# Eight layers on one core: 64- and 65-row products given 128 contracted rows

## The chip, the core and the metric

The program runs on one core of a Trainium2 chip, in one launch. The metric is the device time of that launch in microseconds (us). A core has an engine for matrix products (PE, with its weight loads shown as PEld), one for elementwise work and reductions (DVE), one for activation functions (ACT), a general one (POOL), and SP, which issues DMAs. The engines run on their own and meet at semaphores. A matrix product contracts over rows (partitions): a stationary operand is loaded, a moving operand streams through, and the result lands in one of eight banks of PSUM, from where DVE or ACT must take it.

## The reference

An input of 4 sequences of 576 tokens of width 64 (64 image patches, embedded, and 512 text tokens) passes through eight layers, each added to the stream: h = h + layer(layernorm(h)). All is float32.

```
L0_attn  linear attention (features, causal), projection, layernorm, GELU MLP 64-256-64, layernorm
L0_ffn   product-key retrieval: top 16 of 64x64 keys per head, 8 heads; attention over what was fetched
L1_attn  Toeplitz mixing by FFT with a learned position MLP
L1_ffn   rotary attention, then 8 gated experts, two per token
L2_attn  attention over the 10% most important tokens
L2_ffn   tree of depth 7: logits of nodes on a path, weights of the nodes applied
L3_attn  value = sigmoid((x Wq) x^T) x
L3_ffn   shared MLP 64-64-128-64 with biases, 4 experts 64-128-64-64 with biases, two per token
```

## The kernel before

Tokens are padded to 640 a sequence, so there are 2560 columns or 20 tiles of 128 tokens. `core.h` holds the stream and `core.xn` the normed one, tokens on partitions; `core.xnT` holds the normed one turned, features on partitions, with 65 rows: 64 features and a row of ones, so that a bias can ride as the weight's 65th row. `core.ones` is one row of ones.

The layers run one after the other, and each is a chain of stages. A stage is a block: every engine has its list of instructions in it, written in the order in which they run, and at a block's end all engines meet. `norm_stage` norms h and lets PE turn it, tile by tile, with an identity as the moving operand (line 295). `turn_stage` turns other tiles (315). `product_stage` (354) makes out = lhsT of a tile times weights, some tiles to a PSUM bank, and one engine takes each bank; several terms accumulate into one bank. `wide_product_stage` (384) has the weights stationary and 512 tokens moving. `Loads` issues the weights' DMAs ahead of a norm, and the product waits for them. `set_stage` (686) is a block in which POOL fills tiles with a constant.

Products that contract 64 rows (features alone) or 65 (with the ones): the linear layer's qkv (535) and its scores, its MLP's first product gelu_up (384, `gelu_w`), the retrieval layer's query (1031), the Toeplitz layer's uv and half of its output (354), the rotary layer's input (354, `rot_attn_w_in`) and output, the routers, the sparse layer's products and scores (2262), the tree's logits (354, `path_w_n`), the sigmoid layer's query (384, `sig_w`) and scores (2610), and in the last layer the first and third product of each expert (2701, 2721) and the shared ones (2701, 2711). The retrieval layer's scores (809) contract 128 rows: `peer_qT_padded` has the query in rows 0 to 63 and zeros below.

Two biases are products of their own: in the tree's logits `ones` times `path_b_n`, 256 columns for each tile, and in the last layer `ones` times `mlp_s3b` (2725). Both contract one row. A float32 product shows as two passes in the trace.

The last layer loops five times over 512 tokens (`Fori`, line 2694). In a turn PE issues, for four experts and then the shared MLP, the first layer of the next, the third of the one before and the second of this one; ACT takes the first two (2744, 2753), DVE the third (2774) and adds it to h (2781).

## Time and profile before

| | us |
|---|---|
| median of three runs | 4671.95 (4667.51 to 4688.16) |
| profiled execution | 4668.31 |
| its span | 4666.6 |
| PE busy | 3854.2 (83%) |
| DVE busy | 2645.1 (57%) |
| ACT busy | 1503.3 (32%) |
| POOL busy | 346.3 (7%) |

Busy times are unions over one engine; several engines are busy at once, so they don't add up to the span. The profiler also records the clock that PE was granted: 1.00 is 2.4 GHz and 0.50 is 1.2 GHz, and a value between is a mean over a stretch with both. Over the whole span it is 0.825. In a row of the trace, 65*128 65x192 means 65 contracted rows, 128 stationary columns, and 192 moving columns.

### The profile page before, as it was taken

The page shows a single profiled execution, that of the slowest core. Times are in us where ns is not written, and L with a number is a line of the kernel's source. Part 1 is how long each engine was busy: PE and PEld are TensorE (multiplying, and loading weights), DVE is VectorE, ACT ScalarE, POOL GpSimd, SP SyncE. Part 2 cuts the span into 40 slices and gives each one's busy share as a digit, 9 for nine tenths or more (in the row PEclk, how much of TensorE's full clock was granted, in tenths as well). Part 3 has the DMA queues.
Part 4 walks back from the last instruction along what each step waited for, and adds up shares of the span by engine and source line. Part 5 has one row for each costly group of instructions (what it writes and reads, how often), then busy time and mean ns, then how long its engine had stood idle before and what let it go on. Part 6 is the DMA issues. An engine that isn't in the chain of part 4 may idle for free. (4 is left out here: it accounts for less than half of the span.)

```text
span 4666.6 us, 57383 instructions
## 1 busy us (share of the span) xinstructions
PE 3854.2 (83%) x17186; PEld 2283.9 (49%) x17186; DVE 2645.1 (57%) x7749; ACT 1503.3 (32%) x2940; POOL 346.3 (7%) x345
## 2 busy tenths in 40 slices
PE   5538889999999999998989788669594854999778
PEld 4325545444544454444666555458473531444544
DVE  3369877878877885553343311243455437999111
ACT  2213444444444445443343310144321223000211
POOL 0000000000000000000000011020000001554100
PEclk7569999999999999998798779655696557999555
DMA  0102344344334444440000200000100004000000
GB/s 8 47 10 87 90 102 91 84 100 88 97 87 86 101 92 98 101 109 18 19 24 21 78 0 0 3 1 0 30 0 1 0 1 90 0 0 0 1 4 5
DMA packets 139232, 206.78 MB, mean 44 GB/s; under 512 B 34146, under 2 KB 118066, under 8 KB 133751
## 3 DMA queue, kind: packets, MB, share of 16 engines
q1 hardware_dynamic: 138999, 203.99, 18.3%
q8 instruction: 108, 1.77, 0.2%
q14 instruction: 125, 1.02, 0.1%
HBM read 114.61 MB, written 10.03 MB: 27 GB/s over the span
## 5 line engine op out<-in xcount | busy, mean ns | idle before, releaser
L1254 PE MATMUL psum<-pk_W,pk_kv 128*128 128x512 f32 (+1 forms) x2560 | 1204.1, 552 | 10.0 <-issue 9.6
L1485 DVE SCALAR_TENSOR_TENSOR pk_W<-psum,pk_E 128x512 f32<-128x512 f32 (+1 forms) x1280 | 810.6, 633 | 440.6 <-ACT pk_E L1352 407.4
L1352 ACT ACTIVATE pk_E<-psum 128x512 f32<-128x512 f32 (+1 forms) x1280 | 709.1, 555 | 1004.9 <-PE psum L1244 1001.6
L1254 PEld LDWEIGHTS psum<-pk_W,pk_kv 128*128 128x128 f32 x2560 | 465.4, 191 | 173.7 <-issue 27.0
L1243 PE MATMUL psum<-pk_stack,pk_spread 128*128 128x512 bf16 (+1 forms) x1280 | 462.0, 361 | 90.3 <-DVE pk_W L1485 54.2
L2475 PE MATMUL psum<-tree_w,tree_x 128*128 128x512 bf16 x1728 | 383.2, 380 | 110.6 <-PEq L120 90.3
L1244 PE MATMUL psum<-pk_stack,pk_spread 128*128 128x512 bf16 (+1 forms) x1280 | 459.4, 359 | 0.0
L1243 PEld LDWEIGHTS psum<-pk_stack,pk_spread 128*128 128x128 bf16 x1280 | 125.1, 98 | 445.0 <-DVE pk_W L1485 349.1
L2475 PEld LDWEIGHTS psum<-tree_w,tree_x 128*128 (+1 forms) x1728 | 168.2, 99 | 312.2 <-issue 121.5
L2546 DVE COPY_PREDICATED leaf_acc<-leaf_path,psum 128x512 f32<-128x512 uint32 x468 | 309.1, 727 | 4.7 <-PE psum L2475 2.5
L1244 PEld LDWEIGHTS psum<-pk_stack,pk_spread 128*128 128x128 bf16 x1280 | 125.7, 98 | 241.9 <-issue 232.2
L1218 PEld LDWEIGHTS psum<-pk_ranked,pk_onehot 128*128 128x128 bf16 x2304 | 167.7, 149 | 116.2 <-issue 103.0
L1218 PE MATMUL psum<-pk_ranked,pk_onehot 128*128 128x128 bf16 x2304 | 171.4, 229 | 57.5 <-DVE pk_onehot L1443 57.5
L1188 POOL TENSOR_TENSOR pk_parts<-pk_left,pk_parts 128x512 bf16<-128x512 f32 (+1 forms) x40 | 44.0, 1100 | 1815.4 <-ACT pk_parts L1323 1815.4
L1439 DVE TENSOR_TENSOR pk_onehot<-pk_idf,pk_count 128x2048 bf16<-128x2048 bf16 x144 | 175.4, 1218 | 1.2 <-PE psum L1218 0.6
L809 PE MATMUL psum<-peer_kv,peer_qT_padded 128*128 128x128 f32 (+4 forms) x320 | 165.0, 609 | 5.9 <-DVE peer_v L1049 3.4
L879 ACT ACTIVATE peer_probs<-peer_probs,peer_stat 128x128 f32<-128x128 f32 (+4 forms) x160 | 96.3, 602 | 225.3 <-DVE peer_stat L914 225.3
L295 PE MATMUL psum<-ident,xn 128*64 128x128 f32 x160 | 34.6, 411 | 159.8 <-DVEq L269 145.7
L911 DVE CUSTOM_DVE_ANT_0 peer_probs<-psum,peer_mask 128x128 f32<-128x128 f32 (+4 forms) x160 | 85.8, 536 | 125.9 <-PE psum L809 114.4
L1955 PE MATMUL psum<-moe_x,moe_w 128*85 x480 | 111.7, 383 | 43.8 <-PEq L120 42.2
L1059 PE MATMUL psum<-peer_v,peer_pT 128*128 128x64 f32 (+2 forms) x960 | 144.5, 296 | 0.0
L1059 PEld LDWEIGHTS psum<-peer_v,peer_pT 128*128 128x128 f32 (+2 forms) x960 | 128.7, 209 | 21.9 <-issue 16.8
(511 smaller groups left out, 5264.8 us busy)
## 6 DMA issues: line engine op xcount, KB each, us to landing
pk_kv<-in_kv SPq DMA_DIRECT2D x40, 2048.0 KB, 7.8
pk_stack<-pk_parts SPq DMA_DIRECT2D x768, 64.0 KB, 2.5
pk_stack<-pk_marks SPq DMA_DIRECT2D x256, 64.0 KB, 2.6
peer_kv<-peer_kept SPq DMA_DIRECT2D x32, 288.0 KB, 2.8
peer_kept<-pk_made SPq DMA_DIRECT2D x32, 256.0 KB, 2.1
tree_weights_x<-in_tree_w SPq DMA_DIRECT2D x32, 256.0 KB, 4.6
pk_stack<-pk_parts SPq DMA_DIRECT2D x192, 32.0 KB, 2.0
dft_cos<-in_cos SPq DMA_DIRECT2D x1, 2596.5 KB
```

Source lines behind the costliest of these rows:

```text
L809: last = nc.tensor.matmul(ps[0:r, bank, 0:min(w, BANK)], q, self.kT[:, u, 0:min(w, BANK)], start=True, stop=True)
L1059: last = nc.tensor.matmul(ps[0:r, 1, c * d:(c + 1) * d], self.pT[0:k, self.pT_at[c] + m * r:self.pT_at[c] + (m + 1) * r], self.v1[0:k, u, ...
L1218: last = nc.tensor.matmul(ps[:, 6 + h // 4, h % 4 * P:(h % 4 + 1) * P], onehot[:, h % 2, :, :, r], ranked[:, r, :], start=(r == 0), stop=( ...
L1243: nc.tensor.matmul(ps[:, n % 2, 0:N], spread[:, 1, c % 2, :], of, start=True, stop=True)
L1244: nc.tensor.matmul(ps[:, 2 + n % 2, 0:N], spread[:, 0, c % 2, :], of, start=True, stop=True).then_inc(x_made, 1)
L1254: nc.tensor.matmul(ps[:, 4, 0:N], kv[:, k % 2, c, :], W[:, n % 3, 0:N], start=(c == 0), stop=(c == CHUNKS - 1)).then_inc(acc_done, 1)
L1352: nc.scalar.activation(E[:, n % 2, 0:width(k)], ps[:, 2 + n % 2, 0:width(k)], ACT.Exp).then_inc(e_made, 1)
L1439: steps.do(nc.vector.tensor_tensor(onehot[:, h % 2, :, :, :], idf[:, :, h, :].unsqueeze(2).to_broadcast([P, 2, KEYS, TOP]), count64[:, :, ...
L1485: nc.vector.scalar_tensor_tensor(W[:, n % 3, 0:width(k)], ps[:, n % 2, 0:width(k)], TOP + 0.5, E[:, n % 2, 0:width(k)], ALU.is_gt, ALU.mul ...
L1955: last = nc.tensor.matmul(ps[0:HALF, 3 * which + u % 3, :], w[:, lo:lo + HALF], x[:, bass.ds(g * BANK, BANK)], start=(k == 0), stop=(k == 2))
L2475: last = nc.tensor.matmul(ps[:, n % BANKS, :], x[:, bass.ds(t * P, P)], w[:, c * BANK:(c + 1) * BANK], start=(k == 0), stop=(k == len(prod ...
L2546: ins = nc.vector.copy_predicated(acc[:, u, level + 1, :, :], over(mask.bitcast(U32), D), bank)
```

## The change

Every tile that is contracted with 64, 65 or 17 rows gets 128: the stationary and the moving one, weights of the layers and turned activations. The host pads the weights with rows of zeros (`rows` in `lay_out`). `core.xnT` becomes 128 rows, filled with ones at the start as the one row was, so rows 65 to 127 are ones that meet zero weight rows. Where neither operand is a weight, or an operand is read as 64 rows before, its lower half is filled by a new `set_stage`: qT and kT of the linear layer, yT of the rotary layer, qT and kB of the sparse layer, qT of the sigmoid layer, six in all. Number and width of these products stay; the retrieval layer's first stage and the attention of the rotary layer are not touched, nor the sigmoid layer's weighing.

The two one-row bias products go. Their biases are loaded into all 128 partitions, and DVE adds them as it takes the bank: in the last layer in place of a copy, in the tree's logits in place of a copy by ACT.

```diff
     with Stage(nc, "lin") as st:
-        w_qkv = st.sb("w_qkv", [D + 1, 3 * D])
+        w_qkv = st.sb("w_qkv", [P, 3 * D])
...
-        qT = st.sb("qT", [D, COLS])
-        kT = st.sb("kT", [D, COLS])
+        qT = st.sb("qT", [P, COLS])
+        kT = st.sb("kT", [P, COLS])
...
+        set_stage(nc, "lin_padding", [(qT[D:P, :], 0.0)])
+        set_stage(nc, "lin_padding_k", [(kT[D:P, :], 0.0)])
...
-        w1 = st.sb("w1", [D + 1, 4 * D])
+        w1 = st.sb("w1", [P, 4 * D])
...
         last = nc.tensor.matmul(ps[0:D, 0, 0:hi - lo], self.w_q[:, h * D:(h + 1) * D],
-                                self.core.xnT[0:D, b * PAD + lo:b * PAD + hi], start=True, stop=True)
+                                self.core.xnT[:, b * PAD + lo:b * PAD + hi], start=True, stop=True)
...
+        set_stage(nc, "sparse_padding", [(qT[D:P, :], 1.0)])
+        set_stage(nc, "sparse_padding_k", [(kB[D:P, :, :], 0.0)])
...
-            product_stage(nc, core, "rot_qkv", [(lambda t: core.xnT[0:D, t * P:(t + 1) * P], w_in[:, :])], width,
+            product_stage(nc, core, "rot_qkv", [(lambda t: core.xnT[:, t * P:(t + 1) * P], w_in[:, :])], width,
...
-            product_stage(nc, core, "tree_logits", [(lambda t: xT2[0:D, t * P:(t + 1) * P], w_n[:, :]),
-                                                      (lambda t: core.ones[:, :], b_n[:, :])], NODES,
-                          lambda t0, t1, made: nc.scalar.activation(logit[:, t0:t1, :], made, ACT.Copy), engine="scalar", tiles=DENSE, loads=loads)
+            product_stage(nc, core, "tree_logits", [(lambda t: xT2[:, t * P:(t + 1) * P], w_n[:, :])], NODES,
+                          lambda t0, t1, made: nc.vector.tensor_tensor(logit[:, t0:t1, :], made, rows_of(b_n[:, :], t1 - t0), ALU.add),
+                          tiles=DENSE, loads=loads)
...
+        set_stage(nc, "sig_padding", [(qT[D:P, :], 0.0)])
         norm()
-        wide_product_stage(nc, core, "sig_q", [(D, [(w[:, :], lambda c0, c1: core.xnT[0:D, c0:c1])])],
-                           lambda c0, c1, _, made: nc.scalar.activation(qT[:, c0:c1], made, ACT.Copy), loads=loads)
+        wide_product_stage(nc, core, "sig_q", [(D, [(w[:, :], lambda c0, c1: core.xnT[:, c0:c1])])],
+                           lambda c0, c1, _, made: nc.scalar.activation(qT[0:D, c0:c1], made, ACT.Copy), loads=loads)
...
-                                last = nc.tensor.matmul(out, h2[0:D + 1, e % 2, k * P:(k + 1) * P], e3[:, e, :],
+                                last = nc.tensor.matmul(out, h2[:, e % 2, k * P:(k + 1) * P], e3[:, e, :],
                                                         start=True, stop=True)
                             else:
-                                nc.tensor.matmul(out, g2[:, k * P:(k + 1) * P], s3[:, :], start=True, stop=False)
-                                last = nc.tensor.matmul(out, core.ones[:, :], s3b[:, :], start=False, stop=True)
+                                last = nc.tensor.matmul(out, g2[:, k * P:(k + 1) * P], s3[:, :], start=True, stop=True)
...
-                            ins = nc.vector.tensor_copy(part[:, e % 2, :, :], made)
+                            ins = nc.vector.tensor_tensor(part[:, e % 2, :, :], made, rows_of(s3b[:, :], 4), ALU.add)
...
-        core.xnT = sb("xnT", [D + 1, COLS])
+        core.xnT = sb("xnT", [P, COLS])
...
+    rows = lambda w, n=P: np.concatenate([w, np.zeros((n - w.shape[0], *w.shape[1:]), w.dtype)], axis=0)
...
-        "qkv_aug": join(g["L0_attn_qkv_w"], g["L0_attn_qkv_b"]),
-        "proj_aug": join(g["L0_attn_proj_w"], g["L0_attn_proj_b"]),
+        "qkv_aug": rows(join(g["L0_attn_qkv_w"], g["L0_attn_qkv_b"])),
+        "proj_aug": rows(join(g["L0_attn_proj_w"], g["L0_attn_proj_b"])),
...
+        "o_aug": rows(join(g["L1_attn_o_w"].T, g["L1_attn_o_b"]), 2 * P),
```

In the tree's logits PE has, before (`path_w_n` is the nodes' weight, `path_b_n` its bias):

```order
L315 MATMUL psum<-ident,path_twice 128x128 x18
L308 UNCONDITIONAL_BRANCH
L345 UNCONDITIONAL_BRANCH
L354 MATMUL psum<-path_w_n,path_xT 128x256
L354 MATMUL psum<-path_b_n,ones 128x256
L354 MATMUL psum<-path_w_n,path_xT 128x256
L354 MATMUL psum<-path_b_n,ones 128x256
```

and with the change (18 tiles, all the same):

```order
L315 MATMUL psum<-ident,path_twice 128x128 x18
L308 UNCONDITIONAL_BRANCH
L345 UNCONDITIONAL_BRANCH
L354 MATMUL psum<-path_w_n,path_xT 128x256 x18
L344 UNCONDITIONAL_BRANCH
L2464 UNCONDITIONAL_BRANCH
```

The bias rows are gone and nothing else stands between the tile products. At the end of a turn of the last loop PE has, before (`mlp_s` and `mlp_g` are the shared MLP's weights and activations, `mlp_s3b` its last bias):

```order
L2721 MATMUL psum<-mlp_e,mlp_h 128x64 x4
L2705 REGISTER_ALU
L2711 MATMUL psum<-mlp_g,mlp_s 128x512
L2724 MATMUL psum<-mlp_s,mlp_g 128x64
L2725 MATMUL psum<-mlp_s3b,ones 128x64
L2724 MATMUL psum<-mlp_s,mlp_g 128x64
```

and with the change:

```order
L2727 MATMUL psum<-mlp_e,mlp_h 128x64 x4
L2711 REGISTER_ALU
L2717 MATMUL psum<-mlp_g,mlp_s 128x512
L2730 MATMUL psum<-mlp_s,mlp_g 128x64 x4
L2700 REGISTER_ALU
L2700 COMPARE_AND_BRANCH
```

Four bias products a turn are gone; the order of the others stays. On POOL, between the embedding and the linear attention, there was before:

```order
L197 ISA
L197 AFFINE_SELECT ident<-ident 128x128
L176 UNCONDITIONAL_BRANCH
L522 UNCONDITIONAL_BRANCH
L524 MEMSET lin_qkv 128x20
```

and with the change:

```order
L197 ISA
L197 AFFINE_SELECT ident<-ident 128x128
L176 UNCONDITIONAL_BRANCH
L685 UNCONDITIONAL_BRANCH
L688 MEMSET lin_qT 64x2560
L684 UNCONDITIONAL_BRANCH
L685 UNCONDITIONAL_BRANCH
L688 MEMSET lin_kT 64x2560
L684 UNCONDITIONAL_BRANCH
L524 UNCONDITIONAL_BRANCH
L526 MEMSET lin_qkv 128x20
```

Two blocks with a fill each stand there now ahead of the layer's constants; the norm's block lies behind them.

## Rows read from the trace of the kernel before

**Rows 1.** The page: granted clock of PE in tenths, in 40 slices.

```profile
PEclk7569999999999999998798779655696557999555
```

**Rows 2.** Stretches of PE: bounds, length, busy (instructions), granted clock, DMA share, GB/s.

```profile
130.90:148.30 17.40, 17.37 (x20) 0.50 0.00 0
2679.20:2692.30 13.10, 13.09 (x40) 1.00 0.01 2
2947.70:2962.30 14.60, 14.56 (x80) 0.60 0.00 0
3015.60:3037.30 21.70, 21.66 (x40) 0.50 0.00 0
3550.30:3558.00 7.70, 7.62 (x10) 0.58 0.00 0
3643.90:3749.40 105.50, 90.66 (x280) 0.50 0.00 0
4353.30:4362.10 8.80, 8.76 (x10) 0.50 0.00 1
4367.40:4386.90 19.50, 19.50 (x41) 0.50 0.00 0
4386.90:4412.10 25.20, 25.20 (x102) 0.50 0.00 1
4496.10:4658.90 162.80, 154.35 (x340) 0.50 0.00 0
```

**Rows 3.** Groups of PE: shapes, count | busy us, mean ns | idle before.

```profile
L535 PE MATMUL psum<-lin_w_qkv,xnT 65*128 65x192 f32 x40 | 11.3, 474 | 1.3 <-PEq L162 1.3
L354 PE MATMUL psum<-sparse_w_qkv,xnT 65*128 65x192 f32 x40 | 6.7, 328 | 1.0 <-PEq L256 1.0
L1031 PE MATMUL psum<-xnT,peer_w_q 64*64 64x64 f32 (+1 forms) x128 | 46.4, 443 | 17.2 <-DMA peer_kv<-peer_kept 13.7 <-DVE peer_qT_padded L1043 3.5
```

**Rows 4.** Around a rise of the clock: stretches, columns as in rows 2.

```profile
3570.90:3575.40 4.50, 4.45 (x6) 0.51 0.00 0
3575.40:3577.70 2.30, 2.28 (x6) 1.00 0.00 0
```

**Rows 5.** Retrieval layer, PE in time (start, us, ...), then stretches as in rows 2.

```profile
2165.89 3.25 PE L809 MATMUL psum<-peer_kv,peer_qT_padded 128*128 128x128 f32 x6 [0.86 <-DVE peer_v L1049]
...
2165.90:2169.10 3.20, 3.19 (x7) 0.51 0.00 0
2169.10:2175.90 6.80, 5.72 (x30) 1.00 0.15 43
```

**Rows 6.** Tree's logits in order of time, as in rows 5.

```profile
3784.36 0.67 PE L354 MATMUL psum<-path_w_n,path_xT 64*128 64x256 f32 x2 [0.73 <-PEq L308]
...
3790.15 1.22 PE L354 MATMUL psum<-path_b_n,ones 1*128 1x256 f32 x2
...
3791.30 1.22 PE L354 MATMUL psum<-path_w_n,path_xT 64*128 64x256 f32 x2
...
3824.42 2.56 DVE L2406 TENSOR_SCALAR path_right<-tree_logit 128x4608 f32<-128x4608 f32 x1 [40.49 <-PEq L344]
```

**Rows 7.** A turn of the last loop: length, PE, PEld, DVE, ACT busy; then rows.

```profile
4528.57:4561.08 32.51, 30.87 (x70) 15.69 (x69) 4.25 (x10) 6.31 (x10) 0.00 (x0) 0.50 0.00 0
...
4551.64 1.94 PE L2721 MATMUL psum<-mlp_e,mlp_h 65*128 65x64 f32 x8 [0.86 <-ACT mlp_h L2753]
...
4556.17 0.66 PE L2724 MATMUL psum<-mlp_s,mlp_g 128*128 128x64 f32 x2 [0.78 <-ACT mlp_g L2755]
...
4556.76 0.69 PE L2725 MATMUL psum<-mlp_s3b,ones 1*128 1x64 f32 x2
```

**Rows 8.** A fill of POOL in time, linear layer.

```profile
96.98 2.23 POOL L686 MEMSET lin_aT<- 65x2560 f32 x1 [69.36 <-DVEq L682]
...
99.54 4.45 PE L315 MATMUL psum<-ident,lin_attn 128*64 128x128 f32 x20 [6.09 <-PEq L682]
```

**Rows 9.** 128-row passes with new weights each, Toeplitz layer, in time.

```profile
2740.00 6.07 PE L1746 MATMUL psum<-dft_a,dft_cos 128*128 128x192 f32 x18 [1.96 <-PEq L162]
```

More of the change, by code:

```diff
@@ L650, in _ @@
                 nc.vector.tensor_tensor(attn[:, :, :], attn[:, :, :], over(den[:, :], D), ALU.mult)
-        aT = st.sb("aT", [D + 1, COLS])
-        w_proj = st.sb("w_proj", [D + 1, D])
+        aT = st.sb("aT", [P, COLS])
+        w_proj = st.sb("w_proj", [P, D])
         loads = Loads(nc, st, "proj_landed", [(w_proj[:, :], I["proj_aug"])])
@@ L1829, in toeplitz_stage @@
             set_stage(nc, "g1_ones", [(g1[:, :], 1.0)])
-            loads = Loads(nc, at, "landed", [(w_o0[:, :], I["o_aug"][0:P, :]), (w_o1[:, :], I["o_aug"][P:CHANNELS + 1, :]),
+            loads = Loads(nc, at, "landed", [(w_o0[:, :], I["o_aug"][0:P, :]), (w_o1[:, :], I["o_aug"][P:2 * P, :]),
                                             (w_t[:, :], I["t_aug"])])
@@ L2062, in rotary_experts_stage @@
             width = 5 * D
[L2063 to L2064 removed]
+            w_in = at.sb("w_in", [P, width])
+            w_out = at.sb("w_out", [P, D])
             cos, sin = at.sb("cos", [P, CH, HD]), at.sb("sin", [P, CH, HD])
             qkv = at.sb("qkv", [P, T, width])
[L2067 removed]
+            yT = at.sb("yT", [P, COLS])
             loads = Loads(nc, at, "landed", [(w_in[:, :], I["rot_in"]), (w_out[:, :], I["rot_out"]),
@@ L2381, in tree_stage @@
             xT2 = at.sb("xT2", [P, DENSE * P])
-            loads = Loads(nc, at, "landed", [(w_n[:, :], I["tree_w1"]), (b_n[:, :], I["tree_b1"]),
+            loads = Loads(nc, at, "landed", [(w_n[:, :], I["tree_w1"]), (b_n[:, :], I["tree_b1"][0].partition_broadcast(P)),
                                          (w_b[:, :, :], I["tree_b2"].rearrange("(k p) d -> p k d", p=P))])
@@ L2637, in _ @@
                         act.wait_ge(scored, BEGIN + CH * (b - 1))
-                        nc.scalar.activation(keys[:, u, :], core.xnT[0:D, bass.ds(b * PAD, PAD)], ACT.Copy).then_inc(fetched, 1)
+                        nc.scalar.activation(keys[:, u, :], core.xnT[:, bass.ds(b * PAD, PAD)], ACT.Copy).then_inc(fetched, 1)
                     for u in range(2):
@@ L2908, in lay_out @@
         "rms1_w": g["L1_ffn_ln1_w"], "rms2_w": g["L1_ffn_ln2_w"],
-        "rot_in": rotary_weights(g["L1_ffn_wq"], g["L1_ffn_wk"], g["L1_ffn_wv"]),
-        "rot_out": g["L1_ffn_wo"].T,
+        "rot_in": rows(rotary_weights(g["L1_ffn_wq"], g["L1_ffn_wk"], g["L1_ffn_wv"])),
+        "rot_out": rows(g["L1_ffn_wo"].T),
         **rotary_tables(),
-        "router": g["L1_ffn_router_w"].T,
+        "router": rows(g["L1_ffn_router_w"].T),
         "moe_w13": np.concatenate([g[k].reshape(EXPERTS * HIDDEN, D).T for k in ("L1_ffn_w1", "L1_ffn_w3")], axis=1),
@@ L2914, in lay_out @@
         "moe_w2": g["L1_ffn_w2"].transpose(0, 2, 1).reshape(EXPERTS * HIDDEN, D),
-        "s_qkv": join(g["L2_attn_w_in"].T, g["L2_attn_b_in"]),
-        "s_g1": join(g["L2_attn_gate_w1"].T, g["L2_attn_gate_b1"]),
-        "s_g2": join(g["L2_attn_gate_w2"].T, g["L2_attn_gate_b2"]),
-        "s_out": join(g["L2_attn_w_out"].T, g["L2_attn_b_out"]),
+        "s_qkv": rows(join(g["L2_attn_w_in"].T, g["L2_attn_b_in"])),
+        "s_g1": rows(join(g["L2_attn_gate_w1"].T, g["L2_attn_gate_b1"])),
+        "s_g2": rows(join(g["L2_attn_gate_w2"].T, g["L2_attn_gate_b2"])),
@@ L2919, in lay_out @@
+        "s_out": rows(join(g["L2_attn_w_out"].T, g["L2_attn_b_out"])),
         **tree_weights(g["L2_ffn_w1s"], g["L2_ffn_b1s"], g["L2_ffn_w2s"], g["L2_ffn_b2s"]),
-        "sig_w": g["L3_attn_q_weight"],
-        "m_gate": join(g["L3_ffn_gW"], g["L3_ffn_gb"]),
-        "m_s1": join(g["L3_ffn_sW1"], g["L3_ffn_sb1"]), "m_s2": join(g["L3_ffn_sW2"], g["L3_ffn_sb2"]),
+        "sig_w": rows(g["L3_attn_q_weight"]),
+        "m_gate": rows(join(g["L3_ffn_gW"], g["L3_ffn_gb"])),
+        "m_s1": rows(join(g["L3_ffn_sW1"], g["L3_ffn_sb1"])), "m_s2": rows(join(g["L3_ffn_sW2"], g["L3_ffn_sb2"])),
@@ L2923, in lay_out @@
         "m_s3": g["L3_ffn_sW3"], "m_s3b": g["L3_ffn_sb3"].reshape(1, D),
-        "m_e1": np.concatenate([g["L3_ffn_eW1"].transpose(1, 0, 2), g["L3_ffn_eb1"][None]], axis=0),
+        "m_e1": rows(np.concatenate([g["L3_ffn_eW1"].transpose(1, 0, 2), g["L3_ffn_eb1"][None]], axis=0)),
         "m_e2": g["L3_ffn_eW2"].transpose(1, 0, 2), "m_e2b": g["L3_ffn_eb2"].T,
-        "m_e3": np.concatenate([g["L3_ffn_eW3"].transpose(1, 0, 2), g["L3_ffn_eb3"][None]], axis=0),
-        "w_pk": g["L0_ffn_Wq_pk"], "w_q": g["L0_ffn_Wq"], "w_o": g["L0_ffn_Wo"],
+        "m_e3": rows(np.concatenate([g["L3_ffn_eW3"].transpose(1, 0, 2), g["L3_ffn_eb3"][None]], axis=0)),
@@ L2928, in lay_out @@
+        "w_pk": g["L0_ffn_Wq_pk"], "w_q": rows(g["L0_ffn_Wq"]), "w_o": g["L0_ffn_Wo"],
         "pk_blocks": pk_blocks(g["L0_ffn_pk_keys"]),
```

59 lines of the change are left out of this document (28 added, 31 removed).

## The prediction, made before the change was run

> **What bounds the kernel now.** I read the page first: PE is busy 83% of the span, DVE 57%, ACT 32%. The row of granted clock is the one that matters here: 0.9 in the long middle, but 0.5 to 0.7 at the start, from slice 27 on in many slices, and 0.5 in the last three [rows 1]. So PE, the busiest engine, runs at 1.2 GHz in several stages in which it has hardly a gap. The second view is the busy time of PE over chosen stretches [rows 2]. Reader, compare the first two numbers of a row with the clock: gelu_up 17.37 us busy of 17.40, the rotary input product 21.66 of 21.70, the sigmoid query product 8.76 of 8.80, its scores 19.50 of 19.50 (a second such burst follows), all at 0.50 to the end, and the last layer's loop 154.35 of 162.80 at 0.50. All of these contract 64 or 65 rows, or mix such products with others. The same kind of product runs at 1.00 where 128-row transposes had raised the clock before it: the Toeplitz product of 65 rows, 13.09 us busy at 1.00 [rows 2].
>
> What a clock level is worth is read from equal shapes: 40 passes of 65x192 take 11.3 us in the linear layer (clock mostly low) and 6.7 us in the sparse layer (1.00) [rows 3]. Over columns: 13.10 us for 40 passes of 384 are 0.853 ns a column, 21.70 us for 40 of 320 are 1.70 ns [rows 2]; at the higher level a wide product takes half.
>
> Does the clock follow the contracted rows? In this trace no gapless run of 64- or 65-row products raised it, up to 21.7 us long, and it rises in or after 128-row runs: 10 passes of 128x512 start at 3570.95 and the clock rises at 3575.4, 4.4 us later [rows 4]. And do rows of zeros count? The retrieval layer tells: its query tile peer_qT_padded has rows 64 to 127 set to zero, its products are issued with 128 rows, and 3.2 us of them alone take the clock from 0.51 to 1.00 at 2169.1 [rows 5]. Rows that hold zeros count as rows. That is the main ground of my forecast.
>
> The Trainium skill, page "TensorE: Matmul & The Clock Gate", section "The HAM clock gate (the 'warmup' mystery)", lets the clock follow how busy PE has been and does not speak of contracted rows. By that rule padding could give no clock at all, and the result would be that of rival one below. The trace disagrees: 17.37 busy us of 17.40 stayed at 0.50 [rows 2].
>
> **The change, part by part.** All against the profiled execution: 4668.3 us, of which the span is 4666.6; the median shown is 3.6 us higher.
>
> Wide products that stay at 0.50. I let each lose the 4.4 us of [rows 4] at the low level first, and halve the rest (17.40 gives (17.40-4.4)/2). gelu_up 6.5; rotary input 8.65; sigmoid query 2.2; the two score bursts 7.55 each, 15.1 [rows 2]. Behind each ACT empties a bank of 512 columns, which PE at the higher level fills in 2 x 512 x 0.853 = 0.87 us, more than such an eviction takes in the rows of the last layer below; PE stays the bound. The linear layer's first product: the clock is up when it starts, 128 rows should hold it: 11.3 to 6.7, 4.6 [rows 3]. The sparse gate product loses the clock in its course, mean 0.58: 7.70 x 0.42 = 3.2. The Toeplitz output, half of whose terms have 65 rows, mean 0.60: 14.60 x 0.40 = 5.8 [rows 2]. Together 46.
>
> The tree's logits. From the first product at 3784.36 to the DVE step that reads them at 3824.42 are 40.1 us, at the low level; a slot of two bias passes with one contracted row is 1.15 us, the same as the 64-row pair beside it [rows 6]. After: no bias passes, 36 passes of 256 columns x 0.853 ns = 7.9 us; DVE takes the banks over from ACT, some 0.7 us each against 0.87 us of PE, so only the last one shows. 128-row transposes end just before, and the clock is 1.00 by then. 40.1 - 9.5 and a little for a late rise: 30.
>
> The last layer. One of five turns is 32.51 us, PE busy 30.87. Its four pairs of bias passes cost about 0.6 each (the slot from 4556.17 to 4556.76 is that of the pair beside them), 2.4 in all; two waits for ACT, 0.86 and 0.78, do not scale [rows 7]. 32.5 - 2.4 - 1.6 = 28.5, halved 14.2, and the waits again: 15.9. Five are 79.4 against 162.8 [rows 2]; less half of the first 4.4 us: 81. ACT is busy 6.31 and DVE 4.25 in a turn [rows 7], so neither becomes the bound; the bias addition replaces a copy of the same shape and costs nothing that PE waits for. This holds if the clock stays up through the short products of 64 columns at the turn's end.
>
> The sigmoid weighing: 128 rows already, 25.20 us twice, at 0.50, since the products before left it there [rows 2]. Padding does not touch it; it can inherit a raised clock. Bounds: 0 (lost at once, as in the Toeplitz output with its 0.60) and 25 (kept). I take 13.
>
> The sparse scores and softmax: 90.66 us of PE in 105.50 [rows 2], but between bursts PE waits for DVE and ACT, and those waits do not shrink. Bounds 0 and 45 (all of PE halved). I take 9, near the lower end, because in the rows above a raised clock was lost again once PE paused.
>
> The retrieval layer's query product, 128 passes and 46.4 us busy [rows 3], lies among 128-row work and a clock that changes often. Bounds 10 gained, 5 lost by other moments of rise and fall; I take 2. Remaining narrow products (64 columns, about 6 to 7 us each) and transposes that follow a raised stretch: bounds 0 and 12, I take 4. What the 128-row score products of the linear layer gain is nothing: the clock is up there.
>
> What it costs. Six fills on POOL are new, each a block of its own, and a block stops all engines: the fill of lin_aT starts at 96.98 and PE goes on at 99.54, 2.56 us for 2.23 us of fill [rows 8]. Five of this size, 12.8; the fill of kB is 2048 wide, 0.8 of it, about 2.1; with the branches of six blocks I take 16. They lie ahead of norms or between stages, with nothing beside them. The larger weights land behind the norms, as the smaller ones do: nothing.
>
> Sum: 46 + 30 + 81 + 13 + 9 + 2 + 4 - 16 = 169. 4668.3 - 169 = 4499; with the 3.6 us to the median 4503, rounded 4500.
>
> **The rivals.** One: padded rows do not count, the clock stays as it was. Then the tree saves its 18 bias slots of 1.15, 21; the last layer 5 x 2.4, 12; the fills take 16: 17 gained, 4655. For it: in the retrieval layer the other operand is full of data, here whole weight rows are zero and ones meet them. Against it: [rows 5], and transposes raise the clock though their moving operand is an identity.
>
> Two: the clock rises but falls again at every turn of the last layer and in the sigmoid weighing. Half of 81, none of 13 and 9: 169 - 41 - 13 - 9 = 106, 4566. For it: the Toeplitz output fell to 0.60 in short products [rows 2]. Against it: half of its terms had 65 rows, and the last layer has ten products of 512 columns a turn.
>
> Three, the slower one: weight loads that use all rows no longer hide behind the running product. Price: a tree slot of two passes is 1.15 us where 2 x 256 columns at 1.70 ns are 0.87, so 0.14 us a pass lie open [rows 2, 6]. About 1000 passes go from 64 or 65 rows to 128 (128 of them in [rows 3], 340 in the last loop less its bias and 128-row ones, 20 to 80 in each other stage): 140 us, and with the clock not raised 4655 + 140 = 4795. It decides from 0.017 us a pass if the clock stays, from 0.17 if it rises. Against it: 18 passes of 192 columns with 128 rows and new weights each take 6.07 us at the low level, 0.337 each where 192 x 1.70 are 0.326 [rows 9]: 0.01 open.
>
> The same page of the Trainium skill, section "The mechanism", says that a weight load overlaps running products only when the row groups differ; by that rule full-row loads never hide, and the third rival would come. The trace shows it otherwise: 0.01 us [rows 9].
>
> **How the numbers follow.** Forecast 0.82, rival two 0.08, rival one 0.06, rival three 0.04. About 0.5% (23 us) is what a measurement of this kernel can tell from no change. The forecast's own range: on the low side weighing 12 and sparse 15 more, small things 10; on the other weighing 13, sparse 9, rises twice as late 10, retrieval 7, some falls in the last layer 15; not all at once: 4455 to 4550. With a part of rival two 4450 to 4560. Faster: 0.82 + 0.08 + 0.01 of rival one, 0.91; same 0.05; slower 0.04.
>
> **What would show it.** In the profile after: clock 1.00 after the first us of gelu_up, of the rotary input and of the scores; the last loop near 82 us at about 1.00, with turns of 16 us; the tree's logits under 11 us without bias rows; six new fills, 2.2 us each, with all engines idle. If the last loop's clock is 0.5, rival one holds and the main ground is wrong; if it alternates, rival two. Longer weight loads with PE gaps at equal clock would be rival three.

## The result, and the profile after

The changed kernel takes 4481.7 us (median of four, 4470.5 to 4491.2) against 4680.1 for the kernel before in the same runs: ratio 0.9575, 95% interval 0.9534 to 0.9615. Timed again later on another occasion it was 0.9569 (0.9536 to 0.9601). The forecast was 4500, range 4450 to 4560. The execution that was profiled is the slowest of the four, 4491.2 us, 177 less than the profiled one of before.

The page's row of granted clock, in 40 slices, answers to [rows 1]:

```profile
PEclk8569999999999999999878877975579665899968
```

Slices can't be compared one by one, since the span is shorter now, but the last three, 5, 5, 5 before, are 9, 6, 8: the last layer's loop no longer runs at the low level. The stretches below are those of [rows 2], in the same order where both exist: gelu_up, the Toeplitz product, its output, the rotary input, the sparse gate, the sparse softmax, the tree's logits, the sigmoid query, sigmoid scores and weighing together, the last loop. Columns: bounds and length, PE busy (instructions), weight loads, DVE, ACT, POOL, granted clock, DMA share, GB/s.

```profile
133.90:144.50 10.60, 10.56 (x20) 4.36 (x20) 0.00 (x0) 6.66 (x10) 0.00 (x0) 0.83 0.00 1
2663.40:2678.20 14.80, 14.77 (x40) 8.32 (x40) 0.00 (x0) 10.58 (x20) 0.00 (x0) 0.89 0.01 2
2933.50:2942.60 9.10, 9.09 (x80) 8.95 (x80) 1.37 (x2) 0.00 (x0) 0.00 (x0) 1.00 0.00 0
2992.90:3003.90 11.00, 10.99 (x40) 7.47 (x40) 0.00 (x0) 8.30 (x19) 0.00 (x0) 1.00 0.00 0
3524.50:3529.00 4.50, 4.45 (x10) 0.90 (x10) 0.00 (x0) 2.34 (x4) 0.00 (x0) 1.00 0.00 0
3612.00:3703.80 91.80, 66.34 (x280) 46.29 (x280) 52.12 (x101) 32.55 (x65) 0.00 (x0) 0.72 0.00 0
3740.80:3751.10 10.30, 10.26 (x36) 8.37 (x36) 5.53 (x8) 0.00 (x0) 0.00 (x0) 0.78 0.00 0
4282.80:4287.30 4.50, 4.47 (x10) 1.28 (x10) 0.00 (x0) 2.36 (x4) 0.00 (x0) 1.00 0.00 0
4292.60:4358.60 66.00, 65.95 (x280) 54.11 (x280) 1.63 (x6) 18.42 (x26) 0.00 (x0) 0.71 0.00 0
4397.40:4481.30 83.90, 75.61 (x300) 37.29 (x300) 20.39 (x48) 31.52 (x50) 0.00 (x0) 0.98 0.00 0
```

Read the length against the clock: where the clock went from 0.50 to 1.00 the length halves, 21.7 to 11.0 and 8.8 to 4.5, and where it is between, the gain is between. The loop falls from 162.8 to 83.9. One row goes the wrong way: the Toeplitz product, 13.10 at 1.00 before, starts low this time and takes 14.8.

The groups that answer to [rows 3]: shapes, count, busy us, mean ns, idle before:

```profile
L537 PE MATMUL psum<-lin_w_qkv,xnT 128*128 128x192 f32 x40 | 8.2, 373 | 1.3 <-PEq L162 1.3
L354 PE MATMUL psum<-sparse_w_qkv,xnT 128*128 128x192 f32 x40 | 6.7, 328 | 0.9 <-PEq L256 0.9
```

The sparse product is at 1.00 in both traces and takes 6.7 us, with 65 rows and with 128 (one pass lasts 328 ns in both, and passes overlap): full rows cost nothing by themselves, and their weight loads stay hidden. The linear layer's takes 8.2: its first ten passes fill 3.03 us, the other thirty 5.15, so it begins at the low pace. The trace has no record of the clock before 35.1 us, so no level can be given for its start.

The second turn of the loop, as a stretch and then in order of time (start, us, engine, line, operation), answers to [rows 7]:

```profile
4415.43:4431.78 16.35, 14.70 (x62) 7.29 (x62) 4.25 (x10) 6.30 (x10) 0.00 (x0) 1.00 0.00 0
...
4428.10 1.08 PE L2727 MATMUL psum<-mlp_e,mlp_h 128*128 128x64 f32 x8 [0.86 <-ACT mlp_h L2758]
...
4430.87 1.08 PE L2730 MATMUL psum<-mlp_s,mlp_g 128*128 128x64 f32 x8 [0.78 <-ACT mlp_g L2760]
...
4431.98 0.42 DVE L2782 TENSOR_TENSOR mlp_part<-psum,mlp_s3b 128x256 f32<-128x256 f32 x1 [1.77 <-PE psum L2730]
```

A turn is 16.35 us (forecast 15.9). The two waits for ACT are 0.86 and 0.78 as before; they don't scale with PE's clock. The last row is DVE adding the bias: 0.42 us, what the copy took before.

Two of the six new fills in order of time, ahead of the first norm, which answer to [rows 8]; the DVE row is the norm's first step:

```profile
13.70 2.23 POOL L688 MEMSET lin_qT<- 64x2560 f32 x1 [8.17 <-POOLq L155]
16.22 2.23 POOL L688 MEMSET lin_kT<- 64x2560 f32 x1 [0.29 <-POOLq L684]
...
18.78 1.49 DVE L224 TENSOR_REDUCE norm_stat<-h 128x20 f32<-128x1280 f32 x1 [12.05 <-PEq L684]
```

The norm waits for both: 2.52 us from one fill to the next, as forecast.

### The profile page after: what moved, and what is told of

Same layout as the page of the kernel before. It is cut to its first block and busy times, and to the rows that moved or that the text cites. A ratio compares the mean times of both kernels' runs of the same rounds, so it can differ in the third digit from the quotient of the medians.

```text
span 4489.0 us, 57158 instructions
## 1 busy us (share of the span) xinstructions
PE 3640.8 (81%) x16965; PEld 2172.9 (48%) x17110; DVE 2651.9 (59%) x7758; ACT 1496.4 (33%) x2931; POOL 359.1 (8%) x351
## 5 line engine op out<-in xcount | busy, mean ns | idle before, releaser
L1245 PE MATMUL psum<-pk_stack,pk_spread 128*128 128x512 bf16 (+1 forms) x1171 | 420.4, 359 | 80.0 <-DVE pk_W L1487 53.6
L1246 PE MATMUL psum<-pk_stack,pk_spread 128*128 128x512 bf16 (+1 forms) x1280 | 459.4, 359 | 17.7 <-DMA pk_stack<-pk_marks 9.5
```

The lines of the kernel that those rows point to most:

```text
L1245: nc.tensor.matmul(ps[:, n % 2, 0:N], spread[:, 1, c % 2, :], of, start=True, stop=True)
L1246: nc.tensor.matmul(ps[:, 2 + n % 2, 0:N], spread[:, 0, c % 2, :], of, start=True, stop=True).then_inc(x_made, 1)
```

## The experiments

Theory: the clock follows the number of contracted rows. Rivals: the one-row bias products held it down; the values count and not the rows; something ahead of the stages changed. Whole times wander by 20 us between executions, so most verdicts are read in the stages of the profile; each kernel has one profile, the changed one two. All lengths in us; the clock behind.

| stage | before | bias_only | pad_only | loop_65 | changed |
|---|---|---|---|---|---|
| gelu_up | 17.4, 0.50 | 8.8, 1.00 | 8.8, 1.00 | 8.8, 1.00 | 10.6, 0.83 |
| rotary input | 21.7, 0.50 | 21.7, 0.50 | 12.7, 0.87 | 12.7, 0.87 | 11.0, 1.00 |
| sparse qkv | 6.7, 1.00 | 13.1, 0.50 | 8.4, 0.80 | 8.3, 0.80 | 6.7, 1.00 |
| tree's logits | 39.1, 0.53 | 8.0, 1.00 | 37.0, 0.57 | 10.3, 0.77 | 10.3, 0.78 |
| sigmoid query | 8.8, 0.50 | 4.5, 1.00 | 4.5, 1.00 | 4.5, 1.00 | 4.5, 1.00 |
| scores and weighing | 89.1, 0.50 | 89.1, 0.50 | 66.1, 0.71 | 66.0, 0.71 | 66.0, 0.71 |
| last loop | 162.8, 0.50 | 146.7, 0.50 | 98.4, 0.93 | 146.7, 0.50 | 83.9, 0.98 |

A stage can begin at either level, and that differs from profile to profile. So count only those that begin at 0.50: over the 14 profiles of this document, gelu_up, the rotary input and sparse qkv begin there four times with 64 or 65 rows, and stay there to their end each time; they begin there twenty times with 96 rows or more, and rise within the stage each time (means of 0.76 to 0.87).

**bias_only: the biases alone, nothing padded.**

```diff
-            product_stage(nc, core, "tree_logits", [(lambda t: xT2[0:D, t * P:(t + 1) * P], w_n[:, :]),
-                                                      (lambda t: core.ones[:, :], b_n[:, :])], NODES,
-                          lambda t0, t1, made: nc.scalar.activation(logit[:, t0:t1, :], made, ACT.Copy), engine="scalar", tiles=DENSE, loads=loads)
+            product_stage(nc, core, "tree_logits", [(lambda t: xT2[0:D, t * P:(t + 1) * P], w_n[:, :])], NODES,
+                          lambda t0, t1, made: nc.vector.tensor_tensor(logit[:, t0:t1, :], made, rows_of(b_n[:, :], t1 - t0), ALU.add),
+                          tiles=DENSE, loads=loads)
...
-                                nc.tensor.matmul(out, g2[:, k * P:(k + 1) * P], s3[:, :], start=True, stop=False)
-                                last = nc.tensor.matmul(out, core.ones[:, :], s3b[:, :], start=False, stop=True)
+                                last = nc.tensor.matmul(out, g2[:, k * P:(k + 1) * P], s3[:, :], start=True, stop=True)
...
-                            ins = nc.vector.tensor_copy(part[:, e % 2, :, :], made)
+                            ins = nc.vector.tensor_tensor(part[:, e % 2, :, :], made, rows_of(s3b[:, :], 4), ALU.add)
```

> The kernel before, with only the two one-row bias products taken out and DVE adding them; nothing is padded. Theory (the clock follows the contracted rows): the last loop stays at 0.50 and loses its 20 bias pairs of 0.6 us, 162.8 to about 150; in the tree's logits the clock stands at 1.00 when they start, and 64-row products alone should hold it as they do in the Toeplitz product, so 40.1 to about 12. Together 41 less than before, about 4639 us, ratio 0.991. Should 64-row products not hold it, the tree gains only 21 and the sum is 33, about 4647. Rival (the one-row products were what kept the clock low): the loop rises too and falls to about 85 us, in all 105 less, about 4575 us.

Measured: ratio 0.9905 (0.9865 to 0.9944), 44 us less than before by that ratio (26 to 63). Stretches of gelu_up, sparse qkv, the tree's logits, the sigmoid query, scores and weighing, the loop; columns as above:

```profile
134.50:143.30 8.80, 8.76 (x20) 3.72 (x20) 0.00 (x0) 6.66 (x10) 0.00 (x0) 1.00 0.00 0
3519.80:3532.90 13.10, 13.07 (x40) 12.66 (x40) 0.00 (x0) 4.42 (x9) 0.00 (x0) 0.50 0.00 0
3769.30:3777.30 8.00, 7.95 (x36) 6.65 (x36) 5.53 (x8) 0.00 (x0) 0.00 (x0) 1.00 0.00 0
4306.90:4311.40 4.50, 4.45 (x10) 1.25 (x10) 0.00 (x0) 2.37 (x4) 0.00 (x0) 1.00 0.00 0
4317.20:4406.30 89.10, 89.10 (x280) 71.76 (x280) 1.63 (x6) 18.43 (x26) 0.00 (x0) 0.50 0.00 0
4444.40:4591.10 146.70, 138.42 (x300) 67.11 (x300) 20.42 (x49) 31.57 (x50) 0.00 (x0) 0.50 0.00 0
```

The loop stays at 0.50: the rival that the bias products held its clock down falls. The loop loses 16.1 us, more than the 12 expected. The tree is the surprise in size: 64 rows, not padded, 8.0 us at 1.00, the level at which it began here. And the first two rows show unpadded 65-row products at either level: gelu_up, unchanged, at 1.00 here and 0.50 before; sparse qkv, unchanged too, at 0.50 here and 1.00 before. They keep what the transposes ahead leave them. Not every such product does: the sparse gate, 65 rows onto 16 stationary columns, loses the clock in its course in [rows 2].

**pad_only: the padding alone, both biases one-row products.** The reverse of the edit above, made in the changed kernel.

> The changed kernel, but both biases are one-row products again. Theory: the loop keeps its raised clock, with 20 bias pairs of 0.3 us more: 84 to about 90; the tree's logits mix 128-row and one-row passes, 22 us if the clock holds and 40 if it falls, against 11. Sum 17 to 35 more than the changed kernel: 4500 to 4517 us, ratio to before 0.961 to 0.965. Rival (one-row products pull the clock down wherever they stand): the loop falls back to about 150 us or more, in all 95 more, about 4577 us.

Measured: ratio 0.9697 (0.9649 to 0.9745), 4529 us. Expected were 0.961 to 0.965; it is 12 us past the upper end. The tree's logits and the loop as stretches:

```profile
3729.30:3766.30 37.00, 36.96 (x72) 16.13 (x72) 0.00 (x0) 4.78 (x8) 0.00 (x0) 0.57 0.00 0
4417.00:4515.40 98.40, 90.15 (x340) 45.42 (x340) 20.39 (x48) 31.52 (x50) 0.00 (x0) 0.93 0.00 0
```

and the tree's first products in order of time:

```profile
3729.34 0.67 PE L354 MATMUL psum<-path_w_n,path_xT 128*128 128x256 f32 x2 [0.83 <-PEq L308]
3729.94 0.69 PE L354 MATMUL psum<-path_b_n,ones 1*128 1x256 f32 x2
...
3734.32 0.94 PE L354 MATMUL psum<-path_w_n,path_xT 128*128 128x256 f32 x2
3735.19 1.21 PE L354 MATMUL psum<-path_b_n,ones 1*128 1x256 f32 x2
```

Pairs of 0.62 us go over to 1.2 within 6 us: every second pair with one row pulls the clock down, though half have 128. In the loop, where they are one pair in several, the clock dips (0.93) and 20 pairs cost 14.5 us, not the 6 that I had expected.

**loop_65: the last loop's products at 65 rows, all else as changed.**

```diff
-                    cols = core.xnT[:, bass.ds(g * BANK, BANK)]
+                    cols = core.xnT[0:D + 1, bass.ds(g * BANK, BANK)]
...
-                                last = nc.tensor.matmul(out, h2[:, e % 2, k * P:(k + 1) * P], e3[:, e, :],
+                                last = nc.tensor.matmul(out, h2[0:D + 1, e % 2, k * P:(k + 1) * P], e3[0:D + 1, e, :],
```

The weights of the first layer and the shared second product are sliced in the same way.

> The changed kernel, but the products of the last loop contract 65 rows as before (same tiles, sliced to 65 rows); all other stages stay padded, and DVE adds the bias. Theory: the loop enters with the clock low, since narrow router products and a long DVE stretch lie before it, and 65-row products do not raise it: about 150 us at 0.50 against 84, so 66 more than the changed kernel, about 4548 us, ratio 0.972. Rival (the loop rose because of something ahead of it or because the bias pairs went): it stays at about 85 us and the time at about 4482.

Measured: ratio 0.9699 (0.9652 to 0.9747), 4531 us; the loop as a stretch:

```profile
4372.60:4519.30 146.70, 138.44 (x300) 67.14 (x300) 20.39 (x48) 31.57 (x50) 0.00 (x0) 0.50 0.00 0
```

and the end of its second turn in order of time, which the section on the steps uses:

```profile
4429.50 1.94 PE L2730 MATMUL psum<-mlp_s,mlp_g 128*128 128x64 f32 x8 [0.78 <-ACT mlp_g L2760]
4431.24 3.73 PE L2707 MATMUL psum<-xnT,mlp_e 65*128 x4
```

146.7 at 0.50, the same as in bias_only, with all stages ahead of it padded. So 62.8 us of the loop's 78.9 come from its own rows and 16.1 from the biases; nothing comes from what lies ahead. The whole time is 17 us under what I had expected; the profiled retrieval layer of this run is 22 us shorter than that of the changed kernel's profile.

**loop_65_warm: the same, with eight 128-row products ahead of the loop.**

```diff
+                for k in range(8):
+                    nc.tensor.matmul(ps[:, 6 + k % 2, :], e1[:, 0, :], core.xnT[:, 0:BANK], start=True, stop=True)
                 with pe.Fori(0, GROUPS) as g:
```

> The kernel loop_65 with eight additional products of 128 rows and 512 columns ahead of the last loop, into banks that nobody reads. They cost 16 passes, some at 0.87/2 us and some at twice that: about 11 us. Theory: 65-row products do not raise the clock but hold it once raised, as in the Toeplitz product of 65 rows, so the loop runs at 1.00 in about 80 us: loop_65 less 55, about 4493 us. Rival (the clock falls within the first turn, because 65 rows are not enough to hold it either): loop about 145 us, the time of loop_65 plus 8, about 4556 us.

Measured: 0.9711 (0.9659 to 0.9762), no better than loop_65. The additional products, the first turn up to the fall, and the rest:

```profile
4380.00:4389.40 9.40, 9.38 (x17) 4.19 (x18) 0.00 (x0) 0.00 (x0) 0.00 (x0) 0.75 0.01 3
4389.40:4405.20 15.80, 14.15 (x58) 6.74 (x57) 3.40 (x8) 6.30 (x10) 0.00 (x0) 1.00 0.00 0
4405.20:4523.20 118.00, 111.43 (x245) 54.38 (x244) 17.00 (x40) 25.21 (x40) 0.00 (x0) 0.50 0.00 0
```

My theory of the hold falls for this loop: 65 rows kept the raised clock for 15.8 us and lost it at the end of the first turn, where the two waits and the 64-column products lie; it did not come back in 118 us. What held the clock in a product without gaps (13.1 us in the Toeplitz product) did not in this loop; with 128 rows it held. Whether the pauses, the 64-column products or the length lose it was not told apart.

**rows_96 and rows_112: how many rows.** Rotary input, gelu_up, sigmoid query and scores, and the last loop, sliced.

```diff
-                    cols = core.xnT[:, bass.ds(g * BANK, BANK)]
+                    cols = core.xnT[0:96, bass.ds(g * BANK, BANK)]
...
```

> The changed kernel with five places sliced to 96 contracted rows: gelu_up, the rotary input, the sigmoid query, the sigmoid scores, and the products of the last loop that were 65 rows. What counts are the stages, not the whole time: sigmoid scores and weighing together (89.1 us before, 66.0 with 128 rows) and the last loop (146.7 with 65 rows and no bias pairs, 83.9 with 128). Theory (the clock follows the number of contracted rows by degrees): 96 rows fall between, later rises, scores and weighing 66 to 89, loop 84 to 147, not equal to either end. Rival (rows count in blocks of 32 or whenever more than half are used): 96 rows are like 128, 66 and 84 us. Second rival (only a full array counts): like 65 rows, 89 and 147 us.

> The same five places with 112 rows. Theory (by degrees): near the 128-row result, scores and weighing 66 to 72 us, loop 84 to 95. Rival of blocks of 32: 66 and 84. Rival of the full array: 89 and 147 us.

Measured, one execution each; rotary input, scores and weighing, the loop, first with 96 rows:

```profile
2978.00:2992.40 14.40, 14.38 (x40) 9.45 (x40) 0.00 (x0) 8.30 (x19) 0.00 (x0) 0.76 0.00 0
4276.20:4345.00 68.80, 68.78 (x280) 56.47 (x280) 1.63 (x6) 18.40 (x26) 0.00 (x0) 0.67 0.00 0
4383.80:4476.00 92.20, 83.94 (x300) 40.44 (x300) 20.39 (x48) 31.52 (x50) 0.00 (x0) 0.89 0.00 0
```

and with 112:

```profile
2979.00:2991.70 12.70, 12.69 (x40) 8.47 (x40) 0.00 (x0) 8.30 (x19) 0.00 (x0) 0.87 0.00 0
4276.20:4342.10 65.90, 65.88 (x280) 54.27 (x280) 1.63 (x6) 18.39 (x26) 0.00 (x0) 0.71 0.00 0
4380.90:4465.50 84.60, 76.34 (x300) 37.52 (x300) 20.40 (x48) 31.52 (x50) 0.00 (x0) 0.97 0.00 0
```

With 65, 96, 112 and 128 rows the loop takes 146.7, 92.2, 84.6 and 83.9 us. At 96 the clock is raised for most of the loop but not for all of it, 112 is as good as 128. "By degrees" fits, as the share of the time at the higher level; four row counts can't tell a slope from a step between 65 and 112. A rule of the full array would have given 147 at 112. Blocks of 32, as I had put them, would have given 84 at 96 rows; blocks that count once a row of them is in use would make 65 rows equal to 96, and 146.7 and 92.2 rule that out too.

**both_zero: zeros times zeros in the padded rows.**

```diff
-                nc.gpsimd.memset(core.xnT[:, :], 1.0).then_inc(ones_set, 1)
+                nc.gpsimd.memset(core.xnT[:, :], 0.0).then_inc(ones_set, 1)
+                nc.gpsimd.memset(core.xnT[D:D + 1, :], 1.0).then_inc(ones_set, 1)
...
-            set_stage(nc, "rot_padding", [(yT[D:P, :], 1.0)])
+            set_stage(nc, "rot_padding", [(yT[D:P, :], 0.0)])
...
-        set_stage(nc, "sparse_padding", [(qT[D:P, :], 1.0)])
+        set_stage(nc, "sparse_padding", [(qT[D:P, :], 0.0)])
```

> The changed kernel, in which the rows that pad the activations hold zeros too (rows 65 to 127 of xnT, the lower halves of yT and of the sparse qT), so that both operands are zero there in all products of xnT. Theory (rows count, whatever they hold): all stages as in the changed kernel: gelu_up 9 to 11, rotary input 11 to 13, scores and weighing 66, loop 84 us. Rival (the clock follows what is computed, zeros times zeros are idle): as with 64 or 65 rows, 17.4, 21.7, 89 us, and the loop well above 84, since xnT feeds its first layer.

Measured, one execution; gelu_up, rotary input, scores and weighing, the loop:

```profile
132.50:141.30 8.80, 8.78 (x20) 3.64 (x20) 0.00 (x0) 6.58 (x10) 0.00 (x0) 1.00 0.00 0
2978.30:2991.00 12.70, 12.65 (x40) 8.43 (x40) 0.00 (x0) 8.33 (x20) 0.00 (x0) 0.87 0.00 0
4279.00:4344.90 65.90, 65.87 (x280) 54.30 (x280) 1.63 (x6) 18.43 (x26) 0.00 (x0) 0.71 0.00 0
4383.70:4468.20 84.50, 76.25 (x300) 37.49 (x300) 20.40 (x48) 31.54 (x50) 0.00 (x0) 0.97 0.00 0
```

Scores, weighing and loop are as in the changed kernel; gelu_up and the rotary input are as in pad_only and loop_65, for those two stages begin at either level. gelu_up reached 8.8 without padding as well, so the other three tell: zeros against zeros count like ones against zeros. In the loop that holds for the products of xnT alone; its third layer and the shared second product still have ones in the padded rows of their activations, against zero weights.

**third_65: only the loop's short products at 65 rows** (the second change of the diff of loop_65 alone).

> The changed kernel, in which only the third layer of the experts in the last loop contracts 65 rows (16 products of 64 columns a turn); the wide products have 128. It tells which products the loop's clock depends on. If the wide ones carry it, which stream 512 columns each and make most of a turn: loop within 5 us of 84. If the short ones matter as much, since they are half the weight loads: the clock falls in each turn and the loop takes 100 to 147 us.

Measured, one execution: the loop takes 94.0 us.

```profile
4401.50:4495.50 94.00, 85.68 (x300) 42.53 (x300) 20.42 (x49) 31.52 (x50) 0.00 (x0) 0.86 0.00 0
```

Between my two expectations: the wide products raise the clock again and again, and 16 products of 64 columns with 65 rows are enough to lose it now and then. So the short ones have to be padded too.

**after_again, fills_hidden, best, best_warm: what the fills cost, and a better version**, on one chip in the same rounds. fills_hidden moves the six fills into the norms' blocks; best also moves two older fills there and drops a third one-row bias, `ones` times `gelu_b` in the first layer's MLP, that the change had left; best_warm adds products in the norms.

```diff
-        set_stage(nc, "lin_padding", [(qT[D:P, :], 0.0)])
-        set_stage(nc, "lin_padding_k", [(kT[D:P, :], 0.0)])
-        norm()
+        norm(fills=[(qT[D:P, :], 0.0), (kT[D:P, :], 0.0)])
...
-                       (lambda t: hT[:, 1, t * P:(t + 1) * P], w2[:, 1, :]),
-                       (lambda t: core.ones[0:1, :], b2[:, :])], D,
+                       (lambda t: hT[:, 1, t * P:(t + 1) * P], w2[:, 1, :])], D,
...
+                    for k in range((4 if use_mean else 2) + len(vecs)):
+                        nc.tensor.matmul(core.psum[:, 6 + k % 2, :], core.ident[:, :],
+                                         core.h[:, 0:8, :].rearrange("p t d -> p (t d)"), start=True, stop=True)
```

The first piece is of fills_hidden, the second of best, the third of best_warm.

> The changed kernel itself, on the chip of the three kernels below, so that they can be set against it: ratio to before 0.957, about 4482 us. In the profile the stages that follow a rise should come out the same within some 2 us, the retrieval layer within some 15 us, since in the six profiles so far its span lay between 2433 and 2466 us with nearly the same work in it.

> The changed kernel, with the six new fills moved into the block of the layer's norm, where POOL is idle and DVE and ACT work; no block of their own. Theory (each fill stood on the path with all engines idle): 14 us less than the changed kernel, from the starts of stages (5.1 in the linear layer, 2.3 rotary, 4.9 sparse, 1.9 sigmoid), about 4468 us. Rival (DVE's norm steps of 1.49 us get longer while POOL fills beside them): each norm loses what the fill had cost, 0 to 5 gained. Second rival (the fills were covered by weights landing): 0 gained.

> As fills_hidden, and two fills that were there before (att_zero, mlp_ones) go into norms too, about 3 us; and the one-row bias product that the change left in place, in the second product of the first layer's MLP (20 pairs, 0.62 us each at the low clock), goes: DVE adds the bias to the residual beside the product before, where it is idle. That product took 31 us in the changed kernel at about 0.57. Theory (one-row products cost their time and pull the clock down): 31 to 12 us, in all 36 less than the changed kernel, about 4446 us. Rival (64-column products cannot hold the clock in any case, as in the last layer's short ones): 31 to 21, in all 27 less, about 4455.

> As best, with 2 to 6 additional products of 128 rows and 512 columns at the start of every norm that turns its result, where PE is idle for about 7 us; they go to banks that nobody reads. Theory (idle PE costs the next stage its first 4 us at the low level): transposes 4.5 to 3.2 us in nine norms, and 1.7 us each in gelu_up, the Toeplitz, rotary and sparse input products where these start low: 15 less than best, about 4431 us. Rival (DVE feeds the transposes too slowly, or the clock is lost in the gap between): same time as best. Second rival (the additional products run longer than the norm's chain): up to 2 us more for each of ten norms, 20 more than best.

| | median us | ratio to before, 95% |
|---|---|---|
| after_again | 4474.7 | 0.9569 (0.9536 to 0.9601) |
| fills_hidden | 4450.5 | 0.9504 (0.9474 to 0.9534) |
| best | 4431.0 | 0.9467 (0.9437 to 0.9497) |
| best_warm | 4434.3 | 0.9461 (0.9427 to 0.9496) |

The first norm of fills_hidden, in order of time:

```profile
13.81 2.23 POOL L267 MEMSET lin_qT<- 64x2560 f32 x1 [8.27 <-POOLq L155]
...
13.85 1.49 DVE L224 TENSOR_REDUCE norm_stat<-h 128x20 f32<-128x1280 f32 x1 [6.97 <-PEq L155]
15.37 0.70 DVE L225 TENSOR_SCALAR norm_stat<-norm_stat 128x20 f32<-128x20 f32 x1
16.09 2.23 POOL L267 MEMSET lin_kT<- 64x2560 f32 x1
16.11 1.49 DVE L226 TENSOR_TENSOR xn<-h,norm_stat 128x1280 f32<-128x1280 f32 x1
```

The norm starts at 13.85 instead of 18.78, and the long DVE steps take 1.49 us beside the fill as without it; one short step went from 0.18 to 0.70 and ends at 16.07, just behind the fill beside it (16.04). So the fills had been on the path, and 4.9 us here are bought back for 0.5. The medians differ by 24 us where 14 were expected, and the two profiles by 12.7, in which the retrieval layer happens to be 4.4 shorter and the rotary projection, at 0.50 this time, 4.1 longer; 14 lies inside what the two intervals allow.

In best, the second product of the first layer's MLP:

```profile
135.68 9.12 PE L361 MATMUL psum<-gelu_w,gelu_hT 128*128 128x64 f32 x80 [0.94 <-PEq L381]
```

9.1 us at 1.00 against 30.9 at 0.54 in the changed kernel: each tile there had four passes of 128 rows and two of one row. That is the tree's lesson at a place the change had passed over, but the level is not safe there: the same product in best_warm begins at 1.00, falls after 2 us and takes 15.4.

```profile
139.70:155.10 15.40, 15.34 (x80) 15.15 (x80) 1.39 (x3) 0.00 (x0) 0.00 (x0) 0.57 0.01 2
```

So of the 21.8 us between the two profiles some 15.5 are kept even then, and the rest hangs on the clock. Best beats the kernel before by 248 us and the changed one by 44, with intervals that do not overlap. The additional products of best_warm bring nothing: the two intervals all but coincide, and in its profile gelu_up begins at 0.50 behind them, so products ahead of the transposes do not decide alone at which level the next stage begins.

## Why the prediction was right, step by step

The steps in the prediction's order; what was forecast to be gained, what the two profiles gave, and what the runs say of the reason.

| step | forecast | measured | |
|---|---|---|---|
| wide products at 0.50 | 46 | 46.9 | gelu_up 6.8, rotary 10.7, query 4.3, scores 13.4, qkv 3.1, gate 3.1, Toeplitz output 5.5 |
| tree's logits | 30 | 28.8 | by the biases alone 31.1 |
| last loop | 81 | 78.9 | 62.8 by rows, 16.1 by biases |
| sigmoid weighing | 13 | 9.6 | 50.4 to 40.8 |
| sparse softmax | 9 | 13.7 | 105.5 to 91.8 |
| retrieval | 2 | not to be told | its span wanders by 35 |
| small things | 4 | 6 | with the Toeplitz product's loss of 1.7 |
| fills | -16 | -14.6 | 5.1, 2.5, 4.9, 2.1 from norm and stage starts |

*The main ground*, that the clock follows contracted rows and that rows of zeros count, is shown, not only argued, for products of 192 columns and more and for the loop: 65, 96, 112, 128 rows in the same loop, the stages that begin at 0.50, and zeros in both operands. For products of 64 columns alone it does not hold (last section). Rival one is out: it had the last loop at 0.50. The Trainium skill, page "TensorE: Matmul & The Clock Gate", section "The HAM clock gate (the 'warmup' mystery)", has the gate set by how busy PE has been recently. The trace does not agree with that as the whole rule: PE is busy 138.4 of 146.7 us with 65 rows and 75.6 of 83.9 with 128, a smaller share, and it is the second that has the raised clock.

*The wide products* came out to the microsecond, but that is luck: the seven terms are off by up to 2.1 us either way (rotary 8.65 and 10.7, query 2.2 and 4.3, scores 15.1 and 13.4) and cancel. The rotary input gained more than the sum allowed because it began at 1.00 in this profile; in nine others with 96 rows or more it began at 0.50 and took 12.7 to 14.4. And two of the seven have luck in their reason as well. gelu_up and the sigmoid query reached 8.8 and 4.5 us in bias_only without padding. I had read [rows 2] as "65 rows stay low"; the runs show that in these stages 65 rows keep what they are given, and in the profile of before they were given the low level. Padding bounds the loss: begun at 0.50, gelu_up takes at most 10.7 us in the padded profiles instead of 17.4.

*The tree* is the step whose reason was wrong. I gave 21 of the 30 us to the bias passes at the low clock and the rest to the clock that padding raises. But 64-row products without the one-row pairs ran at 1.00 by themselves (8.0 us), and padded ones with the pairs fell to 0.57 (37.0 us). Most of the gain is due to the bias products' removal: they cost their own passes, the clock, and, as below, the pace of their neighbours. How much padding adds hangs on the level at the start, and bias_only has one profile, which began at 1.00. The changed kernel's began at 0.50 and took 10.3; 64-row passes that stay at 0.50 would take 36 x 256 x 1.70 ns, 15.7 us, by my estimate from [rows 2]. So the removal is worth 23 to 31 us, and padding up to 5 of what it leaves; a run of unpadded logits that begin at 0.50 is not among the profiles. This also corrects rival one: without any effect of padding the change would not have given 17 us but bias_only's 44 less the fills' 15, about 30 (11 to 48 by the interval).

*The loop* was sized well; its bias term was 12 where 16.1 were measured, because the shared MLP's own four pairs went faster as well once the pairs between them were gone: in loop_65 the four start at 4429.50 and the next product at 4431.24, 0.44 each at 0.50 where [rows 7] have 0.6; 0.16 x 4 x 5 turns are the 3 to 4 us more. *Weighing and softmax* I had put between bounds; the clock is raised there for part of each burst (0.62 to 0.66, and 0.72) and lost again, as the softmax's low value assumed. *Rival two*, a clock that falls again within the loop, is what 65-row short products do (third_65, 0.86), not 128-row ones. *Rival three* is out: the sparse product of [rows 3] takes 6.7 us with either number of rows. The 0.14 us a pass on which it was priced are what the one-row pairs cost: with full rows and without the pairs the tree's passes take 0.22 us each (8.0 us in best, at 1.00), the pace of their columns.

*The fills* cost what was forecast, and were worth hiding.

## What to carry to other kernels

Look at the granted clock before counting instructions: where PE is busy without gaps at 0.50 in wide products, fill the contracted rows up, with zeros in one operand, in a loop's short products too, and put the fills that this needs beside other work. Do not count on it for a stage of 64-column products. Take one-row bias products out of PE first: they cost more than their own passes (14.5 us in the padded loop, where 20 pairs of 0.3 make 6), and DVE can add the bias in the step that empties the bank anyway.
